# Edge passes of a graph network: one gather for each tile of edges, and dense groups issued between the last steps

### What does this kernel compute?

```python
edge_index = jnp.stack([src, dst])
h = jnp.maximum(_layernorm(x, axis=-1), 0.0)
x = x + gcn(h)            # three times: h = h @ W; out = segment_sum(h[src] * norm, dst) + b; relu
h = jnp.maximum(_layernorm(x, axis=-1), 0.0)
x = x + gin(h)            # agg = segment_sum(w * h[src], dst); relu((h + agg) @ W1 + b1) @ W2 + b2
h = jnp.maximum(_layernorm(x, axis=-1), 0.0)
x = x + attention(h)      # three segment softmaxes over the edges, then a dense output stage
h = jnp.maximum(_layernorm(x, axis=-1), 0.0)
x = x + sage(h)           # mean of h[src] over edges @ W_l + b_l + h @ W_r, rows scaled to norm 1
```

### Which lines change?

- Each pass runs PS = 830 steps and gathers each of the 782 tiles once, into slot tile mod 64. Two more rows of the plan hold, for each step, the slot of its tile and one more than the batch (four tiles) of its tile. TensorE reads the slot into a register and addresses the ring by it.
- SyncE waits for the batches in order and counts each into a semaphore of the pass; before every fourth step VectorE waits for that count to reach the value read from the plan.
- A gather may refill a slot when steps up to 12 before the tile's own number are done, in units of FREE = 4.
- Source rows by tile are loaded, turned and kept in DRAM beside those by step, since the attention still gathers by step; the column is exchanged before the attention and before the last pass.
- From step 788 on, one group of the next dense layer is issued on TensorE after every fourth step, and VectorE drains, or works on the output and norm, between steps too. The sums of these steps go to two or four banks instead of seven. The scale dis or 1/count is applied in each sum; the biases b0 and b1 come with ScalarE's copy.
- ScalarE sends the stores of the table after the GCN dense layers and the GIN norm, and it, not GpSimd, starts AGG from Y.
- Two constant matmuls instead of three go before a product, and none from step 782 on.

```diff
...
@@ -77,9 +77,12 @@
         edge_tiles = nc.dram_tensor("edge_tiles", [NT, FIELDS * P], I32).ap()
-        PLAN = 2
+        PLAN = 4
+        PS = NT + NB - 1
         plan_rows = nc.dram_tensor("plan_rows", [PLAN, SRW], I32).ap()
         rel_rows = nc.dram_tensor("rel_rows", [SRW, P], BF16).ap()
+        src_steps = nc.dram_tensor("src_steps", [P, SRW], I32).ap()
+        src_tiles = nc.dram_tensor("src_tiles", [P, SRW], I32).ap()
...
@@ -132,12 +138,13 @@
         ones_row = hot[0:1, 1, :]
         minus_row = hot[0:1, 2, :].bitcast(I32)
         BATCH = 4
-        FREE = 8
+        FREE = 4
         RING = 64
         HOT_RING = 16
         AHEAD = 6
         SUM_BANKS = PS_BANKS - 1
-        KEEP_BUSY = 3
+        KEEP_BUSY = 2
+        NBATCH = RING // BATCH
...
+        tile_src = Y.rearrange("p b d -> p (b d)")[:, 0:SRW].rearrange("p (s e) -> p s e", s=SR)
+        tile_src_i = tile_src.bitcast(I32)
...
         COLS = [(arr, dest, lo, min(SR, lo + GROUP))
-                for arr, dest in ((rel, rel_col), (ew_f, ew_col), (srcf, src_col), (endr, end_col))
+                for arr, dest in ((rel, rel_col), (ew_f, ew_col), (tile_src, src_col), (endr, end_col), (srcf, step_src))
...
@@ -341,31 +356,56 @@
...
-            def __init__(self, nth):
+            def __init__(self, nth, tail_banks):
                 self.hot, self.multiplied, self.freed, self.added = pass_sems
-                self.before = nth * NS
...
             def product(self, s):
-                t = self.before + s
-                if t % FREE == FREE - 1:
-                    return self.freed, t // FREE + 1
-                return self.multiplied, t - t // FREE + 1
+                freed = self.nth * (PS // FREE) + (s + 1) // FREE
+                if s % FREE == FREE - 1:
+                    return self.freed, freed
+                return self.multiplied, self.before + s + 1 - freed
+            def slot_free(self, t):
+                steps = t + FREE - 1 - RING + NB - 1 + 1
+                return self.nth * (PS // FREE) + ceil_div(steps, FREE) if steps > 0 else 0
+            def bank(self, s):
+                return s % SUM_BANKS if s < NT else self.tail_banks[(s - NT) % len(self.tail_banks)]
+            def lead(self, s):
+                return (SUM_BANKS if s < NT else len(self.tail_banks)) - 1
+            def group_added(self, g):
+                return self.before + NT + groups[g][1] - 1
...
-        passes = [Pass(i) for i in range(5)]
-        batch_here = [sem(f"batch_here{i}") for i in range(RING // BATCH)]
-        def batch_value(nth, s):
-            return 16 * BATCH * (nth * (NS // RING) + s // RING + 1)
+        passes = [Pass(i, (7, 6, 2, 3)) for i in range(4)] + [Pass(4, (7, 6))]
+        batch_here = [sem(f"batch_here{i}") for i in range(NBATCH)]
+        landed = [sem(f"landed{i}") for i in range(5)]
+        def batch_value(nth, t):
+            of_sem = t // BATCH % NBATCH
+            def tiles_to(end):
+                return sum(min(BATCH, NT - lo) for lo in range(of_sem * BATCH, end, RING))
+            return 16 * (nth * tiles_to(NT) + tiles_to(t + 1))
...
@@ -422,6 +461,8 @@
             return load_plan(kind, 0, first, n, NB - 1, "the plan takes the smaller of the block and the last block")
         REGS = 16
+        STAGE_AT = 6
+        DRAIN_AT = 13
...
@@ -446,6 +487,15 @@
             sp.dma_start(after[0:NT - 1, :], dst_in[1:WHOLE + 1].rearrange("(t e) -> t e", e=P)).then_inc(tiles_written, 16)
             sp.dma_start(after[NT - 1:NT, 0:P - 1],
                          dst_in[E - P + 1:E].rearrange("(t e) -> t e", t=1)).then_inc(tiles_written, 16)
+            full = (NT - 1) // P
+            sp.dma_start(tile_src_i[:, 0:full, :],
...
+            sp.wait_ge(cols_made, len(COLS))
+            sp.dma_start(src_steps, step_src).then_inc(src_kept, 16)
+            sp.dma_start(src_tiles, src_col[:, :]).then_inc(src_kept, 16)
...
-            for layer in range(3):
-                store(table[layer % 2], Y, gcn[layer].drained, gcn[layer].before, layer)
-            store(table[1], AGG, norm_gin.normed, norm_gin.before, 3)
+            def count_batches(steps):
+                for t in range(0, NT, BATCH):
+                    sp.wait_ge(batch_here[t // BATCH % NBATCH], batch_value(steps.nth, t))
+                    sp.sem_inc(landed[steps.nth], 1)
+            for nth in range(4):
+                count_batches(passes[nth])
+            sp.wait_ge(src_kept, 32)
+            sp.wait_ge(passes[3].added, passes[3].before + PS)
+            sp.dma_start(src_col[:, :], src_steps).then_inc(src_steps_here, 16)
             store(table[0], QV, q_dense.drained, q_dense.before, 4)
             attention_sync(sp)
+            sp.wait_ge(qsrc_turned, NG * GROUP)
+            sp.dma_start(src_col[:, :], src_tiles).then_inc(src_tiles_here, 16)
             store(table[1], Y, norm_sage.normed, norm_sage.before, 5)
+            count_batches(passes[4])
...
             for layer in range(3):
-                for g, (lo, hi) in enumerate(groups):
-                    gp.wait_ge(gcn[layer].drained, gcn[layer].before + g + 1)
-                    gp.tensor_copy(AGG[:, lo:hi, :], Y[:, lo:hi, :]).then_inc(gcn_started, 1)
                 gathers(gp, layer, table[layer % 2], passes[layer])
             gathers(gp, 3, table[1], passes[3])
...
@@ -621,13 +684,16 @@
             gp.wait_ge(stored[which], 16 * NGR)
             if which == 0:
                 gp.wait_ge(att_masks_stored, 16)
-            for s in range(NS):
-                if s % FREE == 0 and s >= RING:
-                    gp.wait_ge(steps.freed, (steps.before + s - RING) // FREE + 1)
+                gp.wait_ge(src_kept, 32)
+            if which == 5:
+                gp.wait_ge(src_tiles_here, 16)
+            for t in range(NT):
+                if t % FREE == 0 and t >= RING - NB:
+                    gp.wait_ge(steps.freed, steps.slot_free(t))
                 gp.indirect_dma_start(
-                    out=gath_ring[:, s % RING, :], out_offset=None, in_=source[:, :],
-                    in_offset=bass.IndirectOffsetOnAxis(ap=src_col[:, s:s + 1], axis=0)
-                    ).then_inc(batch_here[s % RING // BATCH], 16)
+                    out=gath_ring[:, t % RING, :], out_offset=None, in_=source[:, :],
+                    in_offset=bass.IndirectOffsetOnAxis(ap=src_col[:, t:t + 1], axis=0)
+                    ).then_inc(batch_here[t // BATCH % NBATCH], 16)
...
-            for layer, w in enumerate(("W0", "W1", "W2")):
-                if layer == 0:
-                    dense(pe, gcn[0], [AGG], [w], lambda g: pe.wait_ge(norm_x.normed, norm_x.before + g + 1))
-                else:
-                    dense(pe, gcn[layer], [AGG], [w], lambda g, layer=layer: pe.wait_ge(gcn_biased, NGR * (layer - 1) + g + 1))
-                products(pe, passes[layer])
-            products(pe, passes[3])
-            dense(pe, gin_1, [AGG], ["G1"], lambda g: pe.wait_ge(passes[3].added, passes[3].before + NS))
+            def complete(steps):
+                return lambda g: pe.wait_ge(steps.added, steps.group_added(g))
+            dense(pe, gcn[0], [AGG], ["W0"], lambda g: pe.wait_ge(norm_x.normed, norm_x.before + g + 1))
+            products(pe, passes[0], dense_stages(pe, gcn[1], [AGG], ["W1"], complete(passes[0])))
+            products(pe, passes[1], dense_stages(pe, gcn[2], [AGG], ["W2"], complete(passes[1])))
+            products(pe, passes[2])
+            products(pe, passes[3], dense_stages(pe, gin_1, [AGG], ["G1"], complete(passes[3])))
             dense(pe, gin_2, [Y], ["G2"], lambda g: pe.wait_ge(gin_1.drained, gin_1.before + g + 1))
...
-            products(pe, passes[4])
-            dense(pe, sage_dense, [AGG, Y], ["Wl", "Wr"], lambda g: pe.wait_ge(mean_made, g + 1))
+            products(pe, passes[4], dense_stages(pe, sage_dense, [AGG, Y], ["Wl", "Wr"], complete(passes[4])))
         def dense(pe, d, sources, names, given):
+            for stage_of in dense_stages(pe, d, sources, names, given):
+                stage_of()
+        def dense_stages(pe, d, sources, names, given):
...
-            turn(0)
-            for g, (lo, hi) in enumerate(groups):
-                if g + 1 < NGR:
-                    turn(g + 1)
+            def multiply(g):
+                lo, hi = groups[g]
...
-        def products(pe, steps):
-            for s in range(NS):
-                for _ in range(KEEP_BUSY):
-                    pe.matmul(psum[:, SUM_BANKS, :], iota_b[:, :], busy_rows[:, :], start=True, stop=True)
+            def stage_at(k):
+                if k < NGR:
+                    turn(k)
+                if k >= 1:
+                    multiply(k - 1)
+            return [lambda k=k: stage_at(k) for k in range(NGR + 1)]
+        def products(pe, steps, then=()):
+            then = list(then)
+            if steps.before:
+                pe.wait_ge(steps.added, steps.before)
+            for s in range(PS):
```

(230 more changed lines are left out.)

4 lines of the change are left out of this document (2 added, 2 removed).

### What does the profiler show before the change?

The page is one execution under the profiler, slowest core; times in us unless marked ns, Lnnn a source line. Parts: engine busy times, 40 slices in busy tenths (PEclk is TensorE's granted clock), DMA queues, the critical chain, the costliest instruction groups (busy, mean ns, idle before and its releaser), DMA issues.

```text
span 7236.9 us, 99962 instructions
## 1 busy us (share of the span) xinstructions
PE 5333.0 (74%) x30048; PEld 3426.1 (47%) x30467; DVE 3802.8 (53%) x12655; ACT 1178.4 (16%) x3122; POOL 5036.9 (70%) x5072
## 2 busy tenths in 40 slices
PE   0677777777777777777667777779999984777776
PEld 0444444444444444444344444556666663444444
DVE  7934444444444434444544444468988987333335
ACT  0600000000000000000000000057777773000000
POOL 7067777677777677777567777657777761777774
PEclk9599999999999999999999999989999996999999
DMA  1022222222222222222222222146666650222221
GB/s 51 17 63 53 53 53 53 53 61 53 53 53 53 57 57 53 53 53 53 53 56 53 53 53 53 45 109 142 145 144 144 145 124 24 53 53 53 53 53 51
DMA packets 390629, 481.00 MB, mean 66 GB/s; under 512 B 106605, under 2 KB 292879, under 8 KB 390075
## 3 DMA queue, kind: packets, MB, share of 16 engines
q0 software_dynamic: 160528, 330.23, 18.3%
q1 hardware_dynamic: 226395, 143.05, 8.4%
q10 hardware_dynamic: 3168, 1.31, 0.1%
HBM read 449.69 MB, written 26.88 MB: 66 GB/s over the span
## 4 chain that ended last, share of the span: by engine, by line
POOL 56%; issue 20%; PE 10%; DVE 7%; DMA 5%; SPq 1%; ACT 1%; ACTq 0%; POOLq 0%; DVEq 0%
POOL pool L627 54%; DMA gath<-table,src_col 2%; DMA pool<-edge_attr 2%; DVE pool L1222 2%; POOL gath L609 2%; PE psum L660 1%; PE psum L792 1%; PE psum L783 1%; PE psum L776 1%; PE psum L818 1%; PE psum L740 1%; SPq L527 1%; PE psum L769 1%; PE psum L762 1%; DVE hot L1314 0%
## 5 line engine op out<-in xcount | busy, mean ns | idle before, releaser
L627 POOL DMA_INDIRECT pool<-table,src_col x4160 | 3932.9, 945 | 1439.2 <-issue 1266.3
L749 PE MATMUL psum<-busy_rows,iota_b 128*128 128x512 bf16 x12061 | 3303.3, 381 | 22.3 <-issue 0.4
L751 PE MATMUL psum<-pool 128*128 128x128 f32 x8320 | 1715.0, 288 | 1378.7 <-DVE pool L1347 1378.4
L751 PEld LDWEIGHTS psum<-pool 128*128 128x128 f32 x8320 | 1505.1, 191 | 2345.1 <-DVE pool L1347 1892.5
L1347 DVE TENSOR_SCALAR pool<-iota_f,rel_col,ew_col 128x128 f32<-128x128 f32 x3328 | 1242.1, 375 | 2289.7 <-DMA pool<-table,src_col 2288.7
L749 PEld LDWEIGHTS psum<-busy_rows,iota_b 128*128 128x128 bf16 x12480 | 1235.2, 99 | 546.0 <-issue 8.8
L1358 DVE TENSOR_TENSOR work<-work,psum 128x128 f32 x4160 | 1193.1, 287 | 251.9 <-PE psum L751 225.4
L609 POOL DMA_INDIRECT gath<-table,src_col x832 | 906.9, 1090 | 267.9 <-issue 220.4
L947 ACT ACTIVATE pool<-psum 128x512 f32<-128x512 f32 (+1 forms) x130 | 72.1, 566 | 4278.0 <-PE psum L726 4277.9
L1347 DVE TENSOR_SCALAR pool<-iota_f,rel_col 128x128 f32<-128x128 f32 x832 | 250.2, 302 | 577.9 <-DMA pool<-table,src_col 577.4
L818 PEld LDWEIGHTS psum<-pool,hot 128*128 128x128 f32 x1664 | 221.9, 198 | 120.4 <-issue 109.7
(11 more groups left out here) (195 smaller groups left out, 3769.2 us busy)
## 6 DMA issues: line engine op xcount, KB each, us to landing
pool<-table,src_col POOLq DMA_INDIRECT x4160, 2.5
pool<-edge_attr SPq DMA_DIRECT2D x832, 64.0 KB
pool<-step_masks SPq DMA_DIRECT2D x624, 48.0 KB
pool<-rel_rows SPq DMA_DIRECT2D x208, 128.0 KB
table<-work SPq DMA_DIRECT2D x60, 256.0 KB, 2.3
gath<-table,src_col POOLq DMA_INDIRECT x832
table<-QV SPq DMA_DIRECT2D x12, 256.0 KB, 2.3
out<-X SPq DMA_DIRECT2D x12, 256.0 KB
```

Of the source, the lines that this page charges most:

```text
L627: gp.indirect_dma_start(out=gath_ring[:, s % RING, :], out_offset=None, in_=source[:, :], in_offset=bass.IndirectOffsetOnAxis(ap=src_col[: ...
L749: pe.matmul(psum[:, SUM_BANKS, :], iota_b[:, :], busy_rows[:, :], start=True, stop=True)
L751: pe.matmul(psum[:, s % SUM_BANKS, 0:D], hot_ring[:, s % HOT_RING, :], gath_ring[:, s % RING, :], start=True, stop=True).then_inc(steps.pr ...
```

### How long did it take before?

| measure | value |
|---|---|
| time, median of 3 runs | 7244.13 us (7237.43 to 7245.76) |
| the profiled execution's own time | 7238.71 us |
| its span | 7236.9 us |
| mean granted TensorE clock | 0.962 of full speed |
| busy: TensorE, its weight loads, VectorE | 5333.0, 3426.1, 3802.8 us |
| busy: ScalarE, GpSimd | 1178.4, 5036.9 us |

### Did it help?

New time over old: 0.9479, so faster.

The changed kernel takes 6866.28 us (median of four runs, 6860.92 to 6870.31) against 7244.94 us of the kernel before beside it. The ratio is 0.9479, with a 95% interval of 0.9463 to 0.9495: 379 us less. The profiled execution has a span of 6859.2 us.

What follows compares the result with a forecast made beforehand. GpSimd's gathers, 1.250 us each, were taken to bound the five edge passes; 7244 - 312 (fewer gathers) - 115 (shorter gaps) + 5 (start) = 6822 us, range 6765 to 6895.

Steps and rivals of the forecast that it cites:

- the main term: In the five edge passes: 50 gathers fewer each, 250 in all at 1.250 us, 312 us less.
- the term of the gaps: Between passes and at the end: dense groups run beside the last gathers, 18 + 18 + 29 + 22 + 28 = 115 us less.
- the clock: In the passes: the granted clock should stay, with TensorE still busy about 0.67 us of 1.18 with one filler fewer.
- the end of the last pass: Behind the fifth pass's last gather: 42 us left of 70, VectorE's last stage being more than four steps leave free.
- The strongest case against the gain: In the passes: gathers only 12 tiles ahead stall, over 1.36 us each eats the gain, 1.40 gives about 7410; slower 0.04.
- The first two gaps: Behind the first and second pass: about 19 us each left of 37, for landing, last steps, three or four dense groups, store.
- The 43 tiles: At the end of each pass: the last 48 steps cover only about 43 tiles, some 54 us of gathers.
- The third gap: Behind the third pass: 27 us left of 56, as VectorE's 46 us of output and norm do not all fit between steps.
- the stretch before the attention: From the fourth pass's last gather to the attention's first: about 70 us left of 92.
- The start: Before the first pass: the added source columns and stores cost 5 us.

### Why was the prediction right, and where its sum was off?

The forecast was 6822 us within 6765 to 6895, and 6866 us was measured. The direction and the main term, fewer gathers, held. The time is 44 us above the likeliest case because the term of the gaps, the stretches from the last gather of a pass to the next pass or the end, was too large: 115 us less forecast, 67.5 us less measured. Two steps were wrong, that of the clock and that of the end of the last pass. Times of runs below that are set against 6881.1 us are of kernels with a bounds assertion on VectorE more than the changed one; with that assertion alone it takes 6881.1 us.

**The main cause.** Gathering each tile once takes 50 of 832 gathers from each of five passes, and a pass lasts as long as its gathers. The forecast took 250 gathers at 1.250 us, 312 us. The passes are 308 us shorter, and with 50 idle gathers put into each pass again the kernel took 7192.1 us against 6881.1 us, 311 us more. A gather was 945 ns of GpSimd before and 947 ns after, with 0.3 us between two. The Trainium skill, "DMA: Bandwidth & Descriptors", section "SWDGE vs HWDGE vs iDMA", says that for DMAs issued from GpSimd a core of that engine computes the descriptors in software. No run here shows what GpSimd does in that time; the traces show that it is busy for 945 to 948 ns a gather on average in every kernel.

**The steps did not stall the gathers.** The strongest case against the gain was that gathers that run only 12 tiles ahead would wait for products, over 1.36 us each. They stayed at 1.25 us. In the changed kernel 142 of them are released by a product, for 43 us in all and 0.3 us at most; with a third constant matmul 703 are, for 214 us, and the pass still lasts 976 us. These waits only take the place of the time between two issues: the two together are 1190.1 us with two constant matmuls and 1190.0 us with three.

**The clock.** The forecast said that the granted clock should stay, since one constant matmul fewer would leave TensorE busy about 0.67 us of each step. That step was wrong: in the first pass it went from 0.99 to 0.87, a mix of the two levels 1.2 and 2.4 GHz, with TensorE busy 705 of 976 us after and 779 of 1039 us before. In the passes it cost nothing that the runs can tell, since TensorE is not what a pass waits for: with a third constant matmul put back the clock was 0.98, TensorE's busy time 758 us, the pass 976 us as before and the kernel's time 6877.4 us against 6881.1 us with two. The Trainium skill, "TensorE: Matmul & The Clock Gate", section "A second HAM failure mode: psum-queue depth-cycling", tells of a kernel in which short idle stretches between groups of matmuls made the clock swing between its two levels. The trace agrees in part: the clock swings, and TensorE waits 208 times in the first pass for a one-hot, about once in four steps, 255 us in all. But it waited 198 times and 258 us in the kernel before, at 0.99, so these waits alone do not set it; what the run with 0.98 separates is the third constant matmul.

**The first two gaps** were put at about 19 us each, and are 16.2 and 16.1 us, from 37. Interleaving is worth 13 us of the 21: with all dense groups behind the last step they were 29.3 us. The forecast gave interleaving all of it and priced the simpler work between passes at nothing. It also left three or four dense groups behind the last gather, and VectorE drained six of 13 there. So that the sum comes so near is in part luck: it gave interleaving too much and the simpler work nothing. The 43 tiles that it put under the last 48 steps are about 45, at 16 tiles and 17 steps a block; no term of the sum hangs on them.

**The third gap and the stretch before the attention** were put at 27 of 56 us and about 70 of 92 us. The third is 35.9 us. The other was measured as 81.0 where it had been 95.8 us, a gain of 15 and not 22. Both gains were put 7 to 8 us too high. In both passes VectorE had six of 13 groups still before it when the last gather started; which wait set the two gaps was not taken apart.

**The end of the last pass is the step that failed.** It was forecast to shrink from 70 to 42 us, on the ground that the dense groups run beside the last gathers. It grew to 80.0 us, which is 38 of the 44 us missed. Only three of 13 groups had reached VectorE when the last gather started. In this pass only two PSUM banks are left for the sums, so by the code VectorE can be two steps ahead of TensorE's products at most. A dense group on TensorE (1.84 us of transposes and 2.51 us of multiplies in the trace) then stands in front of a product that VectorE waits for, and VectorE's 3.8 us of drain stands in front of the one-hot that TensorE waits for. The two take turns: 10.1 us for four steps and a group, where a group alone took 3.8 us. With all groups of the last pass issued behind its last step the kernel took 19 us less (6862.0 against 6881.1 us). With TensorE's group moved three steps and VectorE's drain four, so that they run at the same time, a group took 6.2 us and the kernel 32 us less (6848.9 us), with no work taken away; VectorE's waits for products fell from 48.5 to 10.5 us and TensorE's for one-hots from 44.8 to 17.9 us. The clock rose over those groups from 0.73 to 0.95, and TensorE's busy time in a group fell from 6.5 to 5.0 us. On average over those groups, with the assertion in both kernels, a group fell from 11.0 to 6.5 us. So the clock accounts for at most 1.5 of the 4.5 us; the other 3 us are the turns. No run gave the sums of this pass more banks, so that it is the short lead that lets the two take turns is argued from the code and not measured.

**The start** grew by 4.6 us; 5 had been given for the further columns and stores.

### What carries over to other kernels?

Where one engine's issues pace a stage, count the issues: their number times the period gave that part of the gain within 2%, and in the passes a clock 0.12 lower made no difference that the runs can tell. When work is put between the steps of a pipeline, its sum of busy times isn't its price: look at how many steps the producer may run ahead there, and at which steps each engine gets its insert, since two inserts ran here one after the other where the lead was two steps, and at the same time once they were moved by a few steps. Test an insert against leaving the work behind; here the same scheme gained 45 us in four tails and lost 26 us in the fifth.

### What was not expected of the hardware?

One bounds assertion on VectorE behind every 16 steps, 260 in all, came with 15 us more (6881.1 against 6866.3 us), while the profiled spans differ by 21: 9 us at the end, 4 between the passes, 4 over the five passes, 4 elsewhere. Where VectorE had slack, over the passes, the assertions cost little. The attention, whose code was the same in all kernels, varied from 1351.8 to 1359.8 us between them, so differences of a few microseconds between single profiles say nothing about a change elsewhere.
